# A decoder layer on one core: identity products added on TensorE at the start and the end, and the orders of work of all five engines redrawn

**Trace summary.** The page is one execution under the profiler, slowest core; times in us unless marked ns, Lnnn a source line. Parts: engine busy times, 40 slices in busy tenths (PEclk is TensorE's granted clock), DMA queues, the critical chain, the costliest instruction groups (busy, mean ns, idle before and its releaser), DMA issues.

```text
span 357.1 us, 9332 instructions
## 1 busy us (share of the span) xinstructions
PE 288.3 (81%) x3570; PEld 200.5 (56%) x3570; DVE 245.0 (69%) x549; ACT 235.6 (66%) x399; POOL 168.1 (47%) x210
## 2 busy tenths in 40 slices
PE   0543776899999998999899989998999798779740
PEld 0331655656865675667566755676567565635530
DVE  2733375875769896889688967897787476446326
ACT  3573764589769965996589667977796667237311
POOL 5428317515832794269516961485148412152110
PEclk9985596999999999999999999999999999899756
DMA  3920011000100011002200110003000200000000
GB/s 102 254 59 20 3 38 37 2 2 8 33 9 1 8 53 48 3 7 59 74 2 5 33 40 2 6 14 90 3 4 14 59 3 2 29 4 2 29 2 29
DMA packets 15948, 10.64 MB, mean 30 GB/s; under 512 B 2848, under 2 KB 14112, under 8 KB 15904
## 3 DMA queue, kind: packets, MB, share of 16 engines
q1 hardware_dynamic: 15648, 9.91, 10.4%
q10 hardware_dynamic: 256, 0.13, 0.2%
HBM read 4.79 MB, written 2.10 MB: 19 GB/s over the span
## 4 chain that ended last, share of the span: by engine, by line
PE 41%; POOL 17%; issue 16%; ACT 12%; DVE 7%; POOLq 0%; ACTq 0%; DVEq 0%
PE S L750 6%; PE PT L783 5%; POOL kc L452 5%; PE AT L677 5%; PE PA L694 4%; ACT pr L1098 4%; ACT prT L1103 3%; PE PB L802 3%; POOL yout L489 3%; PE PB L839 2%; PE S L763 2%; PE PA L583 2%; PE PA L636 2%; PE PT L583 2%; ACT L1069 2%
## 5 line engine op out<-in xcount | busy, mean ns | idle before, releaser
L1098 ACT ACTIVATE pr<-S,rs 128x1024 f32<-128x1024 f32 x30 | 33.4, 1114 | 24.0 <-PE S L763 24.0
L1415 DVE TENSOR_REDUCE nmax<-S 128x16 bf16<-128x1024 f32 x30 | 36.5, 1218 | 13.8 <-PE S L750 13.8
L802 PEld LDWEIGHTS PB<-v_x,prT 128*64 128x64 f32 x960 | 32.3, 138 | 20.6 <-ACT prT L1103 14.2
L783 PE MATMUL PT<-ident,pr 128*128 128x128 f32 x240 | 38.4, 283 | 4.2 <-ACT pr L1098 2.5
L677 PE MATMUL AT<-q_bd,kc 128*64 128x128 f32 x512 | 34.5, 291 | 8.8 <-DVE at L1363 5.0
L1103 ACT COPY prT<-PT 128x512 f32<-128x512 f32 x60 | 34.7, 578 | 10.3 <-PE PT L783 10.0
L988 ACT ACTIVATE k_bd<-S,k_rows 128x512 f32<-128x512 f32 x64 | 39.3, 708 | 2.7 <-DVE k_rows L1524 2.7
L677 PEld LDWEIGHTS AT<-q_bd,kc 128*64 128x64 f32 x512 | 30.9, 147 | 17.9 <-issue 15.5
L802 PE MATMUL PB<-v_x,prT 128*64 128x18 f32 x960 | 37.5, 214 | 2.9 <-ACT prT L1103 2.2
L783 PEld LDWEIGHTS PT<-ident,pr 128*128 128x128 f32 x240 | 25.8, 140 | 24.4 <-ACT prT L1103 10.3
L452 POOL TENSOR_TENSOR kc<-ke,e_r 128x512 f32<-128x512 f32 x32 | 37.7, 1199 | 2.7 <-POOL ke L436 1.2
(11 more groups left out here) (165 smaller groups left out, 660.9 us busy)
## 6 DMA issues: line engine op xcount, KB each, us to landing
cT<-in_ctxT SPq DMA_DIRECT2D x8, 256.0 KB, 3.3
v_bd<-vt SPq DMA_DIRECT2D x32, 64.0 KB, 2.1
out<-yout SPq DMA_DIRECT2D x8, 256.0 KB, 2.3
q_bd<-qs SPq DMA_DIRECT2D x112, 8.0 KB
x_all<-in_x SPq DMA_DIRECT2D x2, 256.0 KB, 3.2
q_bd<-qs ACTq DMA_DIRECT2D x16, 8.0 KB
wv_s<-in_wv SPq DMA_DIRECT2D x1, 64.0 KB, 2.0
wg_s<-in_wg SPq DMA_DIRECT2D x1, 64.0 KB, 1.9
```

What stands on the lines that cost most here:

```text
L783: last = nc.tensor.transpose(dst[:, P * p:P * p + P], pr_v[:, i % 2, P * (hp * n + p):P * (hp * n + p) + P], ident[:, :])
L802: last = nc.tensor.matmul(dst[L * half:L * half + L, 2 * VC * p:2 * VC * p + 2 * VC], prT_v[:, p, L * half:L * half + L], v_xv[:, g % 2, 2 ...
L1098: nc.scalar.activation(pr_v[:, i % 2, :], s_buf(g, i)[:, :], ACT.Exp, scale=rs2[:, col:col + 1]).then_inc(s_exp, 1)
L1415: nc.vector.tensor_reduce(nmax[:, XH * (i % 2):XH * (i % 2) + XH], cut(s_buf(g, i), XH, L), AX.X, ALU.max, negate=True).then_inc(s_max, 1)
```

**Starting point.**

| | value |
|---|---|
| time, median of 2 runs | 356.51 us (355.42 to 357.59) |
| the profiled execution's own time | 358.85 us |
| its span | 357.1 us |
| PE busy | 288.3 us (81%) |
| DVE, ACT, POOL busy | 245.0, 235.6, 168.1 us |
| PE clock, mean granted | 0.93 of full speed |
| PE busy from 60 to 270 us | 32.0 to 33.5 us of each 35 |

**Computes.**

```python
def reference(x, ctx_1024, mask_1_bf0, L0_attn_conv_w, ...):          # x, ctx: (64, 64, 128) f32
    def _L0_attn_ref(x, conv_w, wq, wkg, wv, wg, bg, wout, aug_balance):   # H = 8 heads
        xc = _causal_dwconv_silu(x, conv_w)                            # 4 taps
        q, kg, v, g = xc @ wq, xc @ wkg, xc @ wv, xc @ wg + bg
        gk = jax.nn.log_sigmoid(kg) / NORMALIZER
        k = 1.0 - jnp.exp(gk)
        o = _gla(qh, kh, vh, gkh, scale)                               # S = S*exp(g) + k v ; o = q S
        aug_w = jnp.einsum('bhld,hd,bhld->bhl', qh, aug, kh)
        o = o + jax.nn.sigmoid(aug_w[..., None] * vh)
        o = (o - mu) * jax.lax.rsqrt(var + LN_EPS)                     # per head
        return jax.nn.silu(g) * o @ wout
    def _L0_xattn_ref(Q, K, V, mask, Wq, Wk, Wv, Wo):                  # 16 heads of 8
        scores = jnp.einsum('bhqd,bhkd->bhqk', q, k) / jnp.sqrt(jnp.float32(Dk))
        attn = jax.nn.softmax(scores, axis=-1)
        return jnp.einsum('bhqk,bhkd->bhqd', attn, v) ... @ Wo.T
    def _L0_ffn_ref(x, w_router, w_block):                             # top 48 of 64 positions
        scores = jnp.einsum('bld,d->bl', x, w_router)
        _, top_idx = jax.lax.top_k(scores, k)
        processed = jax.nn.gelu(jnp.einsum('bkd,de->bke', selected, w_block))
        return x.at[batch_idx, top_idx].set(processed)
    x = x + _L0_attn_ref(_layernorm(x), ...)
    x = x + _L0_xattn_ref(_layernorm(x), ctx_1024, ctx_1024, ...)
    x = x + _L0_ffn_ref(_layernorm(x), ...)
    return x
```

**Patch.** On PE a new piece `keep_awake` multiplies the identity by itself four times into a PSUM buffer that nobody reads: nine of them in `first()`, one at the head of `last()` and two between `x_out2(7)` and `transpose_x2(7)`. The wait for all ten index masks ahead of `first()` becomes a wait for the first of them, and the rest is waited for in `project_qk(0)`. All five lists of work are put into another order. In `step`, among others: on PE `scores(a, 1)` and `attend(a, 0, 0)` move to the end of the step before, `transpose_x2` goes from ahead of `x_scores(n, 0)` to behind two `attend`; on DVE `b_residual` and `b_stats3` move to the end of the step before, and `a_mask(a, 0)` stands ahead of the third tap; on POOL `keys` 2 and 3 go to the head of the next step, and `scale_b2` with them; on ACT `a_keys` 2 and 3 and `b_queries` likewise. In `last()` the router of group 7 goes ahead of its `ffn`.

```diff
     SHARED = 2
     QP = 4
     KPARTS = 4
+    AWAKE = 6
     XHG = XH // RUNS
 
     x_tiles = x.rearrange("b l e -> (b l) e").rearrange("(t p) e -> p t e", p=P)
...
                 scale_a(0)
                 scale_a(1)
                 clear_queries(0, 0)
+                floors(0)
                 clear_queries(0, 1)
-                floors(0)
                 spans(0)
+                clipped_spans(0)
                 clear_queries(0, 2)
-                clipped_spans(0)
                 clear_queries(0, 3)
+                products(0)
                 scaled_keys(0)
-                scale_a(2)
                 keys(0, 0)
-                products(0)
-                center_a(2)
                 keys(0, 1)
-                norm_a(2)
                 keys(0, 2)
                 keys(0, 3)
+                scale_a(2)
+                center_a(2)
+                norm_a(2)
                 floors(1)
                 spans(1)
                 clipped_spans(1)
+                scale_a(3)
                 group_norm(0)
                 products(1)
                 scaled_keys(1)
                 keys(1, 0)
+                center_a(3)
+                norm_a(3)
                 keys(1, 1)
-                keys(1, 2)
-                keys(1, 3)
-                scale_b2(0)
-                center_a(3)
-                scale_a(3)
-                norm_a(3)
 
             def step(n):
                 a, b, c = n + 2, n + 1, n - 1
+                keys(b, 2)
+                keys(b, 3)
                 if has(c):
                     center_b3(c)
+                scale_b2(n)
+                if has(c):
                     scale_b3(c)
                     norm_b3(c)
-                if has(a):
-                    floors(a)
+                if has(a + 2):
+                    scale_a(a + 2)
                 if has(c):
                     route(c)
-                if has(a + 2):
-                    scale_a(a + 2)
+                    route2(c)
+                    count(c)
+                if has(a):
+                    floors(a)
                 group_norm(b)
                 if has(a):
                     spans(a)
+                    clipped_spans(a)
+                    products(a)
                 if has(c):
-                    route2(c)
-                if has(a):
-                    products(a)
-                    clipped_spans(a)
-                if has(c):
-                    count(c)
+                    result(c)
+                if has(a):
+                    scaled_keys(a)
+                    keys(a, 0)
                 if has(a + 2):
                     center_a(a + 2)
                 if has(a):
-                    scaled_keys(a)
-                    keys(a, 0)
                     keys(a, 1)
-                    keys(a, 2)
-                if has(c):
-                    result(c)
-                if has(a):
-                    keys(a, 3)
-                scale_b2(b)
                 if has(a + 2):
                     norm_a(a + 2)
 
             def last():
+                scale_b2(7)
                 center_b3(6)
                 scale_b3(6)
                 norm_b3(6)
...
                 pe.wait_ge(s_xpad, g + 1)
                 if g == 0:
                     pe.wait_ge(w_in, 16 * len(WEIGHTS))
+                    pe.wait_ge(consts2, 10)
                 for n, w in enumerate((wq_s, wkg_s)):
                     for half in range(2):
                         last = nc.tensor.matmul(PA0[L * half:L * half + L, KH * n:KH * n + KH], w[:, :],
...
                                             start=True, stop=True)
                 last.then_inc(s_FF, 1)
 
-            pe.wait_ge(consts2, 10)
+            def keep_awake(g, part):
+                if part >= AWAKE:
+                    pe.wait_ge(s_WC, 1)
+                for i in range(TPG):
+                    nc.tensor.matmul((PA0 if g else PB)[:, P * i:P * i + P], ident[:, :], ident[:, :], start=True, stop=True)
+
+            pe.wait_ge(consts2, 1)
 
             def first():
+                keep_awake(0, 0)
+                keep_awake(0, 1)
+                keep_awake(0, 2)
                 transpose_x(0)
+                context_values(0)
                 context_keys(0)
-                context_values(0)
+                keep_awake(0, 3)
                 project_qk(0)
                 transpose_x(1)
-                project_v(0)
+                keep_awake(0, 4)
+                keep_awake(0, 5)
                 input_means(0)
                 project_g(0)
+                project_v(0)
                 aug_weights(0)
+                project_qk(1)
                 context_keys(1)
                 scores(0, 0)
                 scores(0, 1)
                 attend(0, 0, 0)
-                project_qk(1)
                 attend(0, 0, 1)
                 attend(0, 1, 0)
                 attend(0, 1, 1)
+                project_v(1)
+                keep_awake(0, 6)
                 project_g(1)
-                project_v(1)
+                keep_awake(0, 7)
                 context_values(1)
                 transpose_o(0)
                 aug_weights(1)
+                transpose_x(2)
                 gla_out(0)
-                transpose_x(2)
+                keep_awake(0, 8)
                 queries(0)
                 scores(1, 0)
                 queries2(0)
+                scores(1, 1)
+                attend(1, 0, 0)
 
             def step(n):
                 a, b, c = n + 2, n + 1, n - 1
-                scores(b, 1)
+                x_scores(n, 0)
+                attend(b, 0, 1)
+                attend(b, 1, 0)
                 if has(c):
                     transpose_x2(c)
-                x_scores(n, 0)
-                if has(c):
-                    router(c)
-                attend(b, 0, 0)
-                attend(b, 0, 1)
-                attend(b, 1, 0)
                 less_max(n, 0)
                 attend(b, 1, 1)
                 if has(c):
+                    router(c)
+                if has(a):
+                    project_qk(a)
+                x_scores(n, 1)
+                x_attend(n, 0, 0)
+                if has(c):
                     ffn(c)
-                x_attend(n, 0, 0)
-                x_scores(n, 1)
-                if has(a):
-                    project_qk(a)
+                if has(a):
+                    project_v(a)
                 x_attend(n, 0, 1)
                 less_max(n, 1)
                 x_values(n, 0, 0)
...
                 x_scores(n, 2)
                 x_attend(n, 1, 0)
                 if has(a):
-                    project_v(a)
                     project_g(a)
+                less_max(n, 2)
                 x_attend(n, 1, 1)
-                less_max(n, 2)
                 x_values(n, 1, 0)
                 x_values(n, 1, 1)
                 transpose_o(b)
...
                 x_scores(n, 3)
                 x_values(n, 2, 0)
                 x_attend(n, 2, 1)
+                less_max(n, 3)
+                x_values(n, 2, 1)
                 if has(a + 1):
                     transpose_x(a + 1)
-                less_max(n, 3)
-                x_values(n, 2, 1)
-                if has(a):
-                    aug_weights(a)
                 x_attend(n, 3, 0)
                 if has(a):
                     context_keys(a)
                 x_attend(n, 3, 1)
+                if has(a):
+                    aug_weights(a)
                 x_values(n, 3, 0)
                 x_values(n, 3, 1)
                 gla_out(b)
...
                 if has(a):
                     scores(a, 0)
                 queries2(b)
+                if has(a):
+                    scores(a, 1)
+                    attend(a, 0, 0)
 
             def last():
+                keep_awake(7, 0)
                 x_scores(7, 0)
                 x_scores(7, 1)
+                less_max(7, 0)
                 transpose_x2(6)
-                less_max(7, 0)
+                less_max(7, 1)
+                x_scores(7, 2)
                 router(6)
                 ffn(6)
                 x_attend(7, 0, 0)
                 x_attend(7, 0, 1)
-                x_scores(7, 2)
-                less_max(7, 1)
+                less_max(7, 2)
+                x_scores(7, 3)
                 x_values(7, 0, 0)
                 x_values(7, 0, 1)
-                x_scores(7, 3)
                 x_attend(7, 1, 0)
+                less_max(7, 3)
                 x_attend(7, 1, 1)
-                less_max(7, 2)
+                x_attend(7, 2, 0)
                 x_values(7, 1, 0)
-                less_max(7, 3)
-                x_attend(7, 2, 0)
+                x_values(7, 1, 1)
                 x_attend(7, 2, 1)
-                x_values(7, 1, 1)
                 x_values(7, 2, 0)
                 x_attend(7, 3, 0)
                 x_attend(7, 3, 1)
...
                 x_values(7, 3, 1)
                 x_out(7)
                 x_out2(7)
+                keep_awake(7, 1)
+                keep_awake(7, 2)
```

(182 more changed lines are left out.)

62 lines of the change are left out of this document (24 added, 38 removed).

**Outcome.** The kernel now needs 4.6% less time.

The changed kernel takes 345.37 us (median of 11 runs, 338.22 to 349.57) where the kernel before takes 358.24 us (median of 10 runs, 354.60 to 363.66). The ratio of the two is 0.954, with a 95% interval of 0.946 to 0.962. Both kernels scatter by more than a per cent from run to run, and the scatter goes with TensorE's clock: the shortest run of the changed kernel had a mean granted clock of 0.968, the longest one of 0.929. The ratio is taken from the lower times of each kernel (the two medians alone give 0.964), and the profiled execution of the changed kernel (347.52 us, span 345.8 us) is one of its longer ones.

What follows compares the result with a forecast made beforehand. PE was taken to bound the pipelined middle, busy some 32 of every 35 us. From 356.5 us, 8.5 (steps), 3 (ramp) and 2.5 (end) were taken off: 342.5 us, 334 to 353 in eight cases of ten.

Steps and rivals of the forecast that it cites:

- The steps: Pipelined middle: two PE waits shrink under the new order, 1.2 us less in each of seven steps, 8.5 us together.
- one of its two terms: The two PE waits per period in the steps: 0.49 us for DVE's mask and 0.90 us for POOL's norm.
- the transposes for the router would stop waiting 0.90 us for POOL's norm: Steps: norm inputs come a step earlier, transposes go behind cross scores and two attends; counted within 1.2 us per step.
- the wait of 0.49 us for DVE's mask: Steps: second half of linear scores waits for the mask, moved ahead of a convolution tap; counted within 1.2 us per step.
- POOL's postponed key products: Steps: POOL stands idle 9.09 us of a step, so its two postponed key products should still land in time.
- The ramp: Start of kernel: POOL builds keys before norming the third group, and identity products partly hold the clock; 3 us less.
- the identity products hold the clock only in part: Ramp: added products fill little of a 10.35 us idle stretch, so they hold the clock only in part; within the 3 us.
- The end: End of kernel: router first and perhaps full clock, less a possible small loss on PE's transposes; 2.5 us less.
- the router ahead of the feed-forward product: End: DVE waits for the router (1.12 us) behind the feed-forward product (2.07 us); router first takes 2.0 us off.
- The full clock: End: full clock on PE, if it returns, takes off another 1 us.
- The strongest way to the other side: Steps: badly placed urgent DVE, ACT, POOL pieces cost PE 1 us more per step, 358 us, or 2 us, 365 us.

**Why the prediction was right, and which of its steps were not.**

**The outcome.** Forecast were 342.5 us (334 to 353) and a chance of 0.74 for faster by over 2%; measured were 345.37 us and a ratio of 0.954 (0.946 to 0.962). The forecast took 14.0 us off the 356.5 us known then; between the medians of ten and eleven runs, 358.24 and 345.37 us, it is 12.9 us. The main cause is the new order of the pipelined steps (one period works on all stages of neighbouring groups): five periods between two output projections of the cross attention take 173.22 us and not 180.19, a period 34.64 us and not 36.04. Without any identity product the changed kernel still has a period of 34.53 us and a ratio of 0.958 (0.949 to 0.967; by the medians of all runs 0.978, where the changed kernel has 0.964). With only the new orders of steps and end, the period is 34.54 us and the ratio 0.971 (0.961 to 0.981); with only the identity products they are 36.07 us and 1.013 (1.007 to 1.019). The orders carry most of the gain, and all of it in the steps.

**The steps: 8.5 us forecast, 8.0 us measured.** The forecast was 1.2 us in each of seven steps. The six periods from the first to the seventh output projection took 216.43 us before and 208.42 after; the five of them that ran at full clock gave 1.4 us each. What the forecast had no term for is the stretch behind them, the cross attention of the last group: it took 25.21 us at a mean clock of 0.96 before and 27.61 us at 0.85 after, which takes 2.4 us back. In the trace of the changed kernel without identity products it took 23.94 us at 1.00. The sum of the steps is right, but in part by luck, as one of its two terms was wrong and others made up for it:

- That the transposes for the router would stop waiting 0.90 us for POOL's norm came true; the wait is gone. But when only these transposes and the router behind them were moved back, by one product, in the kernel before, that took only 0.40 us off a period: 3.1 us of waiting vanished in five periods and 2.0 us of time.
- That the wait of 0.49 us for DVE's mask would vanish was wrong. It measures 0.44 us in the changed kernel. The forecast read "waits for DVE" as "DVE comes to it late". It did not: the masked copy takes 1.26 us and began 0.15 us after the first scores had ended (170.56 against 170.41 us in the trace before), and TensorE has one product of 1.13 us to do in that time. An earlier place in DVE's list could win no more than those 0.15 us. More work on TensorE between the two scores could fill the wait; that was not tried.
- The forecast left out the wait of 0.33 us for DVE's last weighed values ahead of their transposes. It also went, 1.0 us in five periods, and it stayed away with POOL's old list put back, so it is due to the other lists.

The timeline of the kernel before, on which the second point rests:

```profile
168.44 1.97 PE L677 MATMUL AT<-q_bd,kc 128*64 128x128 f32 x32
170.34 1.13 PE L731 MATMUL PB<-xT,WqC 128*128 128x512 f32 x2
170.56 1.26 DVE L1363 COPY_PREDICATED at<-causal,AT 128x1024 f32<-128x1024 uint32 x1
171.96 1.97 PE L677 MATMUL AT<-q_bd,kc 128*64 128x128 f32 x32 [0.49 <-DVE at L1363]
```

Of the 7.0 us of five periods, 11.32 - 7.35 = 4.0 us are idle time of TensorE (length less busy time, both from the stretches) and 3.0 us stand in what the profile counts as busy, 168.87 against 165.87 us for nearly the same number of products (2231 and 2229 records). The ends of matmuls are modelled, so the rows don't tell which products ran closer together. That part of the gain is measured but has no wait to its name.

**That POOL's postponed key products would be in time** was right: the list of waits of TensorE in the five periods has none on them. That DVE is slower beside POOL matters little for the time here. In the changed kernel DVE's copy of the selected rows takes 0.74 us on average and not 1.37, and DVE is busy 8.3 us less in five periods. With POOL's old list put back, this copy took 1.10 us, DVE was busy 2.1 us longer, and the period was 34.60 us against 34.54, no difference that can be read.

```profile
L1415 DVE TENSOR_REDUCE nmax<-S 128x16 bf16<-128x1024 f32 x20 | 24.4, 1218 | 7.5 <-PE S L750 7.5
...
L1478 DVE COPY_PREDICATED xn<-taken,gl 128x512 f32<-128x512 uint32 x5 | 6.8, 1370 | 0.0
```

```profile
L1432 DVE TENSOR_REDUCE nmax<-S 128x16 bf16<-128x1024 f32 x20 | 24.5, 1224 | 5.9 <-PE S L748 5.9
...
L1495 DVE COPY_PREDICATED xn<-taken,gl 128x512 f32<-128x512 uint32 x5 | 3.7, 738 | 0.8 <-DVE taken L1477 0.5
```

These are the groups of DVE in five periods, before (first) and after: busy time, mean ns, idle before. The copy, whose operands are all in SBUF, shrinks; the maximum, which reads PSUM, takes 1.22 us in both. In the kernel before, the copy at 198.51 us runs beside POOL's key products; at the very end, where POOL stands idle, the same copy takes 0.73 us in that kernel too. In the changed kernel's five periods POOL waits idle for it. The Trainium skill says, in "GPSIMD Engine Reference", section "Specifications", that POOL's interfaces to SBUF are shared with VectorE and that DVE instructions in a 2-port mode or with two SBUF inputs are the ones that contend. The traces agree (1370 against 738 ns for the copy, 1218 against 1224 for the maximum). The 2.1 us of DVE's time changed the period by less than traces of the same lists differ, so they are worth next to nothing here; the other 6.2 us came with the other lists and weren't tested apart.

**The ramp: 3 us forecast, 2.6 us in the trace.** The reason given was that POOL makes the keys before it norms the third group. The key products of POOL in the kernel before (first, the last two of the four) and with the new ramp alone:

```profile
35.98 2.55 POOL L452 TENSOR_TENSOR kc<-ke,e_r 128x512 f32<-128x512 f32 x2
```

```profile
28.25 4.23 POOL L452 TENSOR_TENSOR kc<-ke,e_r 128x512 f32<-128x512 f32 x4
```

They end at 32.48 us and not at 38.53, TensorE's longest idle stretch there falls from 10.35 to 5.30 us, and the first scores begin at 34.22 us and not at 36.70, after a wait of 2.44 us for the DMAs of q. The other lists and the queue of the DMAs changed with it, and their parts weren't taken apart. The size came out near the forecast by luck of the clock: the first output projection comes at 95.00 us in the kernel before, at 92.80 with the new ramp alone, at 92.44 in the changed kernel and at 89.75 in the changed kernel without identity products, where the first scores ran at full clock and not at half. With the new ramp alone the ratio, 0.987 (0.971 to 1.003), doesn't exclude that nothing changed, so the ramp's share rests on the trace. The forecast said that the identity products hold the clock only in part. That was too mild: the idle stretch behind the first projections is 5.19 us long in the changed kernel, and the clock was at 0.50 behind it. Added alone to the kernel before they cost 1.3%, some 4.6 us by that ratio, and 3.5 us of them stand in the trace's ramp (98.54 against 95.00 us), where groups of them in front of needed products delayed those, sixteen in a row taking 2.93 us. In the ramp the products gave no gain in any trace.

**The end: 2.5 us forecast, 3.1 us in the trace, out of other terms.** The forecast took 2.0 us for the router ahead of the feed-forward product. The end of the kernel before (first two lines), of the changed kernel without identity products (next two), and of the changed kernel:

```profile
343.35 1.12 PE L583 MATMUL PT<-ident,xn 128*128 128x128 f32 x4 [4.63 <-DVE xn L1485]
353.08 0.73 DVE L1478 COPY_PREDICATED xn<-taken,gl 128x512 f32<-128x512 uint32 x1
```

```profile
326.35 1.11 PE L580 MATMUL PT<-ident,xn 128*128 128x128 f32 x4 [4.63 <-DVE xn L1490]
334.90 0.73 DVE L1483 COPY_PREDICATED xn<-taken,gl 128x512 f32<-128x512 uint32 x1
```

```profile
335.60 0.65 PE L829 MATMUL PT<-xT,wr_rep 128*64 128x256 f32 x4 [0.68 <-ACT xT L1131]
336.18 1.91 PE L837 MATMUL PB<-wblk_s,xT 128*128 128x128 f32 x8
336.30 0.42 DVE L1459 COPY rs_all<-PT 128x256 f32<-128x256 f32 x1 [2.09 <-PE PT L829]
...
339.42 0.69 DVE L1482 SCALAR_TENSOR_TENSOR yv<-ysq,yh 128x512 f32<-128x512 f32 x1 [0.53 <-ACT ysq L1138]
```

DVE begins its ranking right behind the router, but then waits for the feed-forward product and its GELU, which now come later. The size of the term is read from two traces in which these products ran at half clock. In the kernel before, the last masked copy begins 9.73 us after the last transposes on TensorE (353.08 - 343.35 us); in the changed kernel without identity products it begins 8.55 us after (334.90 - 326.35). The swap, with DVE's and ACT's lists drawn to it, is worth 1.2 us, not 2.0. The full clock, forecast as another 1, came in the changed kernel's trace: the stretch from the last output projection on takes 17.33 us with the identity products and 18.35 without. Whether the products bring it is open: when they were added alone to the kernel before, the last transposes stood behind the same products and the same idle stretch of 2.85 us and took 1.12 us, as at half clock, where the changed kernel's took 0.66. The remaining 0.9 us of the end is the output projection itself, 2.08 us before and 1.16 after. It took 1.16 us in the changed kernel without identity products too, so it isn't shown to be theirs.

**The strongest way to the other side**, that urgent pieces of the new lists would make TensorE wait 1 us more per step, did not happen with the lists as a whole. The danger was real: with the new lists of the other engines and TensorE's old one, the period was 42.71 us and the kernel took 411.75 us.

**What stays open** is whether the identity products help together with the new orders. The means of all runs are 344.6 us with them (11 runs) and 347.9 us without (6 runs), 3.3 us apart with a standard error of 2.3 us: what they bring lies anywhere between a loss of 1 us and a gain of 8. It isn't in the steps, whose period is the same without them, nor in the ramp of the traces, which is 2.7 us shorter without them. Open is as well which part of the steps' gain belongs to which engine's list: only POOL's and TensorE's old lists were put back.

**What to carry to other kernels.**

Read a short wait between two engines from both sides before counting it as gain: if the engine waited for began at once and simply takes that long, as with the masked copy here, moving its piece does next to nothing. Filler work in front of needed work delays it: alone, the identity products cost 1.3% here. When a critical piece is moved forward, follow the second chain that was moved back; it gave back 0.8 of 2.0 us here. And lists of a hand-made pipeline are changed together: one engine's new list with another's old one can be much worse than either.

**What the runs showed of the hardware that was not expected.**

The scatter of the whole times follows the granted clock: in twelve runs of the changed kernel the shortest, 338.22 us, had 0.968 and the longest, 349.57 us, 0.929. From the sixth output projection of the cross attention to the last, the changed kernel without identity products ran at 1.00 in one trace and took 58.13 us; a kernel with the same lists there took 63.05 us at 0.86. In stretches of 4 us the clock of all these traces stands at 1.00 (2.4 GHz) or 0.50 (1.2 GHz) for most of the time, with values between around the changes from one to the other. The Trainium skill, "TensorE: Matmul & The Clock Gate", Part 1, says that the gate has just these two levels and that the moment of the change differs from run to run for one kernel; the levels in the traces and, for the second, the spread of the changed kernel's runs from 0.929 to 0.968 agree with it. After an idle stretch of TensorE of 5.19 us the clock was at 0.50 although identity products had run without a break from 2.82 to 8.31 us, and others from 17.60 to 19.55 us: these products ahead of an idle stretch did not carry the clock over it. After 2.85 us of idle time behind identity products the clock was at 1.00 in one kernel's trace and at 0.50 in another's.
